# A decoder layer on one core: the two middle groups as straight code in place of a hardware loop

## What was changed

On each of the five engines the loop over the middle groups, `with engine.Fori(1, LAST) as g`, becomes a Python loop, `for g in range(1, LAST)`, with LAST = 3. The program then holds the instructions of group 1 and of group 2 one behind the other, the values to wait for are constants, and no engine jumps back. The instructions of the compute engines, their order and the tiles stay the same.

```diff
@@ SyncE
             group("first", 0, False)
-            with sp.Fori(1, LAST) as g:
+            for g in range(1, LAST):
                 group("middle", g, False)
             group("last", LAST, True)
@@ GpSimd
-            with pool.Fori(1, LAST) as g:
+            for g in range(1, LAST):
                 group("middle", g, False)
@@ ScalarE
-            with act.Fori(1, LAST) as g:
+            for g in range(1, LAST):
                 group("middle", g, False)
@@ VectorE
-            with dve.Fori(1, LAST) as g:
+            for g in range(1, LAST):
                 group("middle", g, False)
@@ TensorE
-            with pe.Fori(1, LAST) as g:
+            for g in range(1, LAST):
                 group("middle", g, False)
             group("last", LAST, True)
             group("after", GROUPS, True)
```

## What the kernel has to compute

```python
x = x + attention(layernorm(x), w_qkv, w_o)              # 16 heads of 128, 16 sequences of 128 tokens, width 256
x = x + xattn(ctx, ctx, layernorm(x), ssm_kernel, D)     # below, head_dim 8
x = x + layernorm(x) @ binarised(weight).T + bias        # weight: sign times mean absolute value of its row

# attention:
scores = einsum('bhqd,bhkd->bhqk', q, k) / sqrt(128); probs = softmax(scores)
values = einsum('bhqk,bhkd->bhkd', probs, v)             # the column sums of probs weigh v
out    = values @ w_o
# xattn, over the channels i, j of a head and along L:
kv  = einsum('bhil,bhjl->bijhl', k, v)
out = irfft(rfft(kv) * rfft(ssm_kernel)) + kv * D        # a causal convolution along L
out = einsum('bijhl,bhil->bjhl', out, q)
```

## Baseline

| what | value |
|---|---|
| median of 3 runs | 573.87 us (573.75 to 574.62) |
| the profiled execution's own time | 575.63 us |
| its span | 573.8 us |
| TensorE matmul busy | 546.9 us (95%) |
| TensorE weight load busy | 483.1 us (84%) |
| VectorE busy | 392.4 us (68%) |
| ScalarE busy | 326.2 us (57%) |
| GpSimd busy | 135.9 us (24%) |
| chain that ended last | PE 90%, issue 4%, DVE 4%, ACT 1% |
| instructions counted | 9786 |

### Its profile

One profiled execution on the slowest core, in us unless ns is written; L12 is line 12 of the kernel. 1 busy time (PEld: TensorE's weight loads), 2 busy tenths in 40 slices (PEclk: granted clock), 3 DMA queues, 4 the chain that ended last, 5 costly groups with the idle time before them and its releaser, 6 DMA issues.

```text
span 573.8 us, 9786 instructions
## 1 busy us (share of the span) xinstructions
PE 546.9 (95%) x3284; PEld 483.1 (84%) x3284; DVE 392.4 (68%) x727; ACT 326.2 (57%) x955; POOL 135.9 (24%) x201
## 2 busy tenths in 40 slices
PE   8999999999999999979999999999999999998565
PEld 6888888889888888968888888898888888897464
DVE  5588676744868997543667887655467888635783
ACT  3767767566566656445666656556557666554200
POOL 4543393530100035220000005323000004423111
PEclk9999999999999999988999999999999999999785
DMA  8897552221222322133122322132122222200001
GB/s 254 279 356 287 188 190 91 74 86 65 72 75 74 111 74 74 38 113 106 43 74 74 111 74 74 38 96 92 70 75 75 74 73 74 94 19 2 0 1 37
DMA packets 42836, 55.63 MB, mean 97 GB/s; under 512 B 3329, under 2 KB 26273, under 8 KB 42657
## 3 DMA queue, kind: packets, MB, share of 16 engines
q1 hardware_dynamic: 42784, 54.97, 29.4%
HBM read 44.45 MB, written 12.61 MB: 99 GB/s over the span
## 4 chain that ended last, share of the span: by engine, by line
PE 90%; issue 4%; DVE 4%; ACT 1%; DMA 0%; POOL 0%; DVEq 0%; ACTq 0%; POOLq 0%
PE bank_s L906 10%; PE bank_q L856 5%; PE bank_q L858 5%; PE bank_o L856 5%; PE bank_q L857 5%; PE bank_o L858 5%; PE bank_v L858 5%; PE bank_o L857 5%; PE bank_v L856 5%; PE bank_v L857 5%; PE bank_k L856 5%; PE bank_k L858 5%; PE bank_k L857 5%; PE bank_x L974 3%; PE bank_c L915 3%
## 5 line engine op out<-in xcount | busy, mean ns | idle before, releaser
L391 POOL TENSOR_TENSOR shared<-ctx_T 128x256 f32<-128x256 f32 (+7 forms) x128 | 67.3, 560 | 234.0 <-DVE ln L664 161.3
L476 ACT ACTIVATE probs<-bank_s,neg_max 128x128 f32<-128x128 f32 x256 | 90.5, 368 | 55.7 <-DVE neg_max L607 55.7
L631 DVE TENSOR_TENSOR v_sb<-bank_c,v_sb 128x512 f32<-128x512 f32 x64 | 44.2, 691 | 63.7 <-PE bank_c L917 63.6
L623 DVE TENSOR_TENSOR probs_lo<-probs,probs_hi 128x512 fp32r<-128x512 f32 x64 | 51.1, 799 | 37.1 <-ACT probs_hi L484 36.9
L856 PE MATMUL bank_o<-wo_hi,vals_hi 128*128 128x256 f32 x256 | 72.2, 282 | 0.9 <-DVE vals_lo L635 0.9
L858 PE MATMUL bank_o<-wo_hi,vals_lo 128*128 128x256 f32 x256 | 71.7, 280 | 0.0
L857 PE MATMUL bank_o<-wo_lo,vals_hi 128*128 128x256 f32 x256 | 71.7, 280 | 0.0
L906 PEld LDWEIGHTS bank_s<-arena 128*128 128x128 f32 x512 | 65.4, 191 | 3.2
L494 ACT ACTIVATE vals_hi<-v_sb 128x512 fp32r<-128x512 f32 x64 | 40.3, 629 | 48.8 <-DVE v_sb L631 46.2
L906 PE MATMUL bank_s<-arena 128*128 128x128 f32 x512 | 67.4, 274 | 0.0
L607 DVE TENSOR_REDUCE neg_max<-bank_s 128x4 f32<-128x512 f32 x64 | 44.1, 689 | 33.9 <-PE bank_s L906 33.4
(11 more groups left out here) (115 smaller groups left out, 1288.9 us busy)
## 6 DMA issues: line engine op xcount, KB each, us to landing
w_hi<-split_weights SPq DMA_DIRECT2D x48, 256.0 KB, 2.6
w_lo<-split_weights SPq DMA_DIRECT2D x48, 256.0 KB, 2.9
w_raw<-in_L_attn_w_qkv SPq DMA_DIRECT2D x32, 128.0 KB, 3.2
split_weights<-w_hi SPq DMA_DIRECT2D x16, 256.0 KB, 3.0
split_weights<-w_lo SPq DMA_DIRECT2D x16, 256.0 KB, 3.3
arena<-in_x SPq DMA_DIRECT2D x8, 256.0 KB, 4.2
shared<-in_L_attn_w_qkv SPq DMA_DIRECT2D x8, 256.0 KB, 4.1
shared<-in_L_attn_w_o SPq DMA_DIRECT2D x8, 256.0 KB, 4.7
```

What stands on the lines that cost most here:

```text
L391: last = nc.gpsimd.tensor_tensor(o, k_i, k_j, ALU.mult)
L476: last = nc.scalar.activation(probs[:, b], bank_s[:, b * SEQ:(b + 1) * SEQ], ACT.Exp, bias=neg_max[:, h % 2, b:b + 1], accum_out=row_sum[: ...
L623: nc.vector.tensor_tensor(probs_lo[:, h % 2], probs[:, :, :], probs_hi[:, h % 2].bitcast(F32), ALU.subtract).then_inc(probs_lo_ready, 1)
L631: nc.vector.tensor_tensor(v, bank_c[:, :], v, ALU.mult).then_inc(vals_ready, 1)
```

## On the chip

The edit saved 0.65% of the run time.

The changed kernel takes 570.37 us (median of 7 runs, 569.36 to 570.55) where the kernel before, timed beside it, takes 573.87 us (median of 7, 571.83 to 576.26). The ratio is 0.9935, with a 95% interval of 0.9916 to 0.9953: faster by 3.5 us, between 2.7 and 4.8. The spread of the runs changes too: 4.4 us from the shortest to the longest before, 1.2 us after.

The account below looks back on a forecast made before the run. TensorE was taken to bound the kernel at the passage from group 1 to group 2; 573.87 us less 2.94 us of pause and 2.96 us of slow matmuls gave 567.97 us, predicted as 568.0 us, range 567.1 to 569.6.

Parts of the forecast that it names:

- the whole price: TensorE's passage from group 1 to group 2: the jump back makes it 15.19 us against 9.29 us without one, 5.90 us more.
- The second half of the price, the clock: First matmuls of group 2 behind the pause: granted clock 0.50, 8 matmuls take 3.50 us; 2.96 us to be saved.
- 573.87 - 2.94 - 2.96 = 567.97 us: Median before, less TensorE's pause at the end of group 1 (2.94 us) and the slow matmuls behind it (2.96 us).
- the term for the jump: End of group 1 on TensorE: removing the jump back saves 5.90 us, 2.94 us of pause and 2.96 us behind it.
- The way to the other side: Fetching code not run just before makes the pause; longer programs bring two such pauses elsewhere, 579.8 us; slower given 0.03.

## Review

### Why the prediction was right in direction and wrong in size

**The main cause.** The kernel became 3.5 us faster (573.87 to 570.37 us, ratio 0.9935) because TensorE no longer jumps back over a whole group at the end of group 1. In the loop it stood 2.4 to 3.3 us behind that jump, and the passage from group 1 to group 2 cost 4.5 to 5.9 us more than the same work without a jump, in three profiles of the kernel before. As straight code the passage takes 9.23 us, as long within 0.06 us as the passage into the last group, which never had a jump. The size of the gain hangs on the executions taken: against 28 further executions of the kernel before (median 574.67 us) the changed kernel with a short loop added, which costs nothing, was 4.3 us faster (570.35 us).

**Whose jump it is: right.** The forecast put the whole price on the chain of TensorE. With straight code on TensorE alone and the loops kept on the other four engines the kernel took 569.30 us; with the loop put back on TensorE alone it took 574.21 us. ScalarE still paused for 2.3 us in the first of these, and TensorE's passage took 9.29 us all the same.

**What in the jump costs: code that is not at hand.** The forecast left open whether jumping or fetching makes the pause. A short loop on TensorE at the same place, with one jump back to an instruction just run, changed nothing: 570.35 us, and the passage took 9.28 us. Nor is it the working out of wait values in registers: the first pass of the loop has that too, and its passage took 9.29 us in the kernel before. At the far jump the queue that carries TensorE's code moved two packets; the changed kernel moved none between 252 and 262 us. In four profiles the first projection started 2.7 to 2.8 us behind the start of the first packet, whether the pause was 2.43 or 3.25 us long. Near against far is shown; that the wait is for those packets is inferred from this fixed distance, and no run changed the packets alone.

**The second half of the price, the clock: right in kind.** The forecast read 2.96 us of the price as matmuls at the granted clock of 0.50, the 1.2 GHz level, behind the pause. When TensorE was made to wait 3.44 us at the same place for GpSimd, with no jump on any engine, the clock fell to that level too, the kernel took 575.95 us, and its runs scattered over 4.5 us. So the fall of the clock goes with standing still and needs no jump. Its size was the mistake: in three profiles of the kernel before, 2.96, 0.41 and 1.70 us of the price lay outside the pauses, with twelve, none and six projection matmuls at the half clock.

**The step that failed: "573.87 - 2.94 - 2.96 = 567.97 us".** The mechanism held; the term for the jump, 5.90 us, was too large, and 3.5 us were gained. It is the price that one profiled execution had paid, and it was taken from a median that pays less. That execution took 575.63 us, 1.76 us more than the median, and both numbers stood in the table. Taken from its own time, 5.90 us leave 569.73 us. The price is not a constant: two further profiles of the same kernel had 4.46 us in an execution of 574.17 us, and 5.21 us in one of 575.50 us. Time less price came out at 569.7, 569.7 and 570.3 us, near the 570.37 us measured. A price of some 3.6 to 4.2 us for the median execution follows by subtraction (573.87 less these), an estimate that no profile of such an execution confirms. Both parts vary. The pause was 2.43 us in one look and 3.17 us in another; and the clock fell in two of the three looks, but stayed at 1.00 in the other, where instead a second pause of 1.62 us came six matmuls later. That the scatter of the times comes with the pause also shows in the runs: from the shortest to the longest they lie 4.4 us apart in the kernel before, 1.2 us in the changed one, and 5.0 us with the loop put back on TensorE alone.

**The rest, 0.64 us** (570.37 against 569.73). In the profiled execution of the changed kernel (570.55 us) it sits at the kernel's end: behind the last block of scores it has 60.84 us, where the kernel before had 60.12 and 60.18 us in two profiles and 60.76 us in the third. The forecast's sum has no term for it. The end follows TensorE's granted clock there: 60.8 us at a mean of 0.77, 60.1 us at 0.79, 59.76 us at 0.81 (straight code on TensorE alone) and 58.23 us at 0.84 (with the wait for GpSimd), though no run changed that clock by itself. So a long end is no cost of the change that could be shown; whether it is more frequent in the changed kernel was not tested, nor how the 0.64 us divide in the median execution.

**The way to the other side did not come about.** Two such pauses at other places of the longer programs would have made 579.8 us. No matmul of the changed kernel's trace waits for "issue", and the queues for code moved no more packets than before (26 and 21 against 29 and 23).

**The range** of 567.1 to 569.6 us was built around the one price and had no room for its scatter, though the runs before the change already lay up to 0.9 us apart from each other and the profiled one lay 1.8 us above their median. Time less price would have given 569.7 us, and the clock at the kernel's end moves that by 0.7 us and more; one profile alone could not show either scatter.

### What to carry to other kernels

Where a trace shows an engine on the critical chain standing still at a loop's jump back, look for the wait as "issue" and compare the passage with one where the same work runs straight on: the difference is what writing the passes out can gain. Here only the engine on the chain had to be written out, and a short loop whose code is at hand cost nothing (9.28 us against 9.29). Before a price read from one profiled execution is taken from a median, compare that execution's own time with the median: if it is longer, take the price from its own time, and look at a second profile before trusting the price.

### What the runs showed of the hardware

- A jump back over a whole group, some 130 us of work, was followed by a pause of 2.4 to 3.3 us. The code seems to come in pieces: the first projection of the new group began 2.7 to 2.8 us behind the start of the first packet of code, and the second projection, in the three of four profiles where it waited, 2.4 to 2.9 us behind the start of the second. At the full clock this made a second pause of 1.62 us; where all matmuls in between ran at half the clock it made 0.03 to 0.34 us or none. So part of what half a clock costs is hidden behind the second piece. That reading fits the packets in the traces, but was not tested by itself.
- After a pause of a few microseconds the clock can fall or not: pauses of 2.94 to 3.44 us were followed by the 1.2 GHz level in all four looks, one of 2.43 us with a second of 1.62 us by none. The Trainium skill ("TensorE: Matmul & The Clock Gate", What's actually happening) says that how many matmuls run slow at the start of a kernel differs from run to run of the same kernel. The traces agree, here in the middle of a kernel: twelve, none and six projection matmuls ran slow behind the pause in three profiles of the kernel before.
- ScalarE's own jump cost it a pause of 2.3 us, at the same moment as TensorE's passage, and cost the kernel nothing: with straight code on TensorE alone the passage took 9.29 us.
